# Score matmuls of three small attentions issued in pairs, a new order of the front, and the last attention begun inside the stage ahead of it

**Trace summary.** How to read it: one execution, slowest core, us unless ns; L and a number is a source line. 1 busy time by engine, 2 the same in 40 slices (tenths; PEclk the granted TensorE clock), 3 DMA queues, 4 the chain that set the end, 5 groups by cost and what they waited for, 6 DMA issues and landing times.

```text
span 550.6 us, 15198 instructions
## 1 busy us (share of the span) xinstructions
PE 519.7 (94%) x6427; PEld 363.7 (66%) x6427; DVE 325.7 (59%) x672; ACT 300.3 (55%) x511; POOL 124.2 (23%) x217
## 2 busy tenths in 40 slices
PE   3999999889999999889999999999979999999997
PEld 2666567546665666435776767676556657999996
DVE  4455475276666665768999999998146685011011
ACT  0356566676656565358887777877714412432221
POOL 5203602644333333340000000000060043000004
PEclk9999999999999999999999999999999998999999
DMA  8914620805554453820000000000080001798823
GB/s 325 402 45 162 228 92 9 284 8 149 146 158 138 147 155 99 301 83 2 4 3 4 4 2 4 3 4 4 2 307 1 1 2 39 240 353 271 309 90 95
DMA packets 35074, 64.37 MB, mean 117 GB/s; under 512 B 3296, under 2 KB 24800, under 8 KB 34624
## 3 DMA queue, kind: packets, MB, share of 16 engines
q1 hardware_dynamic: 34480, 62.35, 34.3%
q0 software_dynamic: 384, 1.05, 0.6%
q10 hardware_dynamic: 144, 0.01, 0.0%
HBM read 59.40 MB, written 4.00 MB: 115 GB/s over the span
## 4 chain that ended last, share of the span: by engine, by line
PE 84%; DVE 8%; POOL 2%; DMA 2%; ACT 2%; issue 2%; SPq 0%; POOLq 0%; DVEq 0%; ACTq 0%
PE ps L1342 14%; PE ps L1612 10%; PE ps L1743 9%; PE ps L1711 8%; PE ps L1757 7%; PE ps L1626 7%; PE ps L1935 6%; PE ps L1443 4%; PE ps L1317 2%; PE ps L1456 2%; PE ps L1469 2%; PE ps L1423 2%; DVE region L1119 1%; DMA ctx64T<-in_ctx64T 1%; PE ps L1367 1%
## 5 line engine op out<-in xcount | busy, mean ns | idle before, releaser
L1119 DVE TENSOR_REDUCE region<-ps 128x1 f32<-128x512 f32 x192 | 124.1, 687 | 17.9 <-PE ps L1711 17.9
L807 ACT ACTIVATE region<-ps 128x1024 f32<-128x1024 f32 (+1 forms) x112 | 105.9, 963 | 19.7 <-PE ps L1743 19.2
L1711 PE MATMUL ps<-ctx_kT,region 96*32 96x512 bf16 x768 | 82.0, 383 | 2.5 <-DVE region L1119 1.8
L1743 PE MATMUL ps<-region,ctx_kT 98*32 98x512 bf16 x832 | 72.5, 381 | 0.6 <-ACT region L785 0.4
L1757 PE MATMUL ps<-region,ctx_v 128*32 128x128 f32 (+1 forms) x1664 | 70.2, 272 | 0.0
L1612 PE MATMUL ps<-region 128*128 128x512 f16 x264 | 62.9, 379 | 0.3 <-DMA region<-in_moe 0.3
L1757 PEld LDWEIGHTS ps<-region,ctx_v 128*32 128x32 f32 (+1 forms) x1664 | 56.7, 109 | 9.4 <-issue 0.3
L857 ACT ACTIVATE region<-ps,ctx_v 128x128 f32<-128x128 f32 x88 | 25.2, 369 | 60.8 <-PE ps L1342 60.8
L502 POOL TENSOR_TENSOR region<-region 128x512 f32<-128x512 f32 x33 | 38.2, 1157 | 64.7 <-ACT region L734 63.3
L1626 PE MATMUL ps<-region 128*128 128x256 bf16 x384 | 47.2, 273 | 0.9 <-DVE region L1066 0.9
L1626 PEld LDWEIGHTS ps<-region 128*128 128x128 bf16 x384 | 37.4, 98 | 12.3 <-DVE region L1066 1.5
(11 more groups left out here) (230 smaller groups left out, 839.9 us busy)
## 6 DMA issues: line engine op xcount, KB each, us to landing
region<-in_w SPq DMA_DIRECT2D x15, 1024.0 KB, 8.5
region<-in_ctxT SPq DMA_DIRECT2D x8, 1601.0 KB, 7.9
region<-gates SPq DMA_DIRECT2D x30, 256.0 KB, 3.4
ctx_kT<-in_w SPq DMA_DIRECT2D x7, 1024.0 KB, 7.3
region<-in_moe SPq DMA_DIRECT2D x33, 192.0 KB, 2.4
attn_weights<-in_wall SPq DMA_DIRECT2D x1, 2152.0 KB, 21.9
slots_x<-zeros SPq DMA_DIRECT2D x1, 1408.0 KB, 10.5
ctx_v<-in_b2row SPq DMA_DIRECT2D x1, 1024.0 KB, 4.6
```

The source lines that it names most:

```text
L807: act.activation(probs[u % NP_][:, 0:512 * n_keys], ps[:, pr:pr + n_keys, :].rearrange("p b n -> p (b n)"), ACT.Exp).then_inc(mq["exp"], 1)
L1119: ins = dve.tensor_reduce(mp[g % 2][:, j // 3, j % 3:j % 3 + 1], bank(4 + n % 2), AX.X, ALU.max)
L1711: ins = pe.matmul(ps[32 * i:32 * i + 32, at, :], QT[0:KQ, b, h + i // 2, 32 * (i % 2):32 * (i % 2) + 32], kT[0:KQ, b, 512 * c:512 * c + 51 ...
L1743: ins = pe.matmul(ps[32 * c:32 * c + 32, 2 * (u % 2) + i, :], kT[0:KQ2, b, k * P + 32 * c:k * P + 32 * c + 32], QT[0:KQ2, b, 8 * r:8 * r + ...
```

**Timings so far.**

| what | us |
|---|---|
| median of 3 runs (lowest to highest) | 552.4 (551.25 to 553.91) |
| the profiled execution's own time | 552.53 |
| its span, first to last instruction | 550.6 |

**Reference program.**

```
x = x + L0_xattn(layernorm(x), ctx)   # causal mask leaves only the first 64 context tokens of each batch
x = x + L0_attn(layernorm(x))         # 16 heads of 16; k and v come from a 64-wide latent
x = x + L0_ffn(layernorm(x))          # 32 experts, top 4 by sigmoid, and a shared one
x = x + L1_xattn(layernorm(x), ctx)   # 16 query heads over ONE k and v of width 16, all 1601 tokens
x = x + L1_attn(layernorm(x))         # causal, 16 heads of 16, then layernorm(x + out)*gamma + beta
x = x + L1_ffn(layernorm(x))          # 8 experts, top 1
```

**Modification.**

1. `unit_scores(g)` becomes `pair_scores(g)` for even g: it waits until DVE has read both units of the pair before (banks 4 and 5), writes the two masks, and then issues the matmuls of both units, r = 0 and r = 1 in turn within each (m, b2). The wait on `at["sc"]` is raised by 2 at the end, so DVE sees both units at once.
2. The order of the calls for "0x" and "0a" on all engines is written anew (PE, ACT, DVE, POOL, and the table HEADS). Among others `kv_project(0)` moves ahead of the second pair, `kv_project(3)` and `(4)` ahead of the first pair of "0a", and more of the last batches' key work moves behind the gate logits.
3. Second cross attention: 15 chunks of maxima instead of 13 ahead of the loop, three of the six query transposes moved from the loop to between chunks 9 and 13 (EARLY_TURNS), and `keep_clock(7, 7)` removed.
4. "1a": its first half is normed on DVE between `add_out(1)` and `add_out(3)`, transposed on PE directly behind the last `values`, and its k and q are projected between `turn_out(15)` and `project_out(3)`; the second half's norm, k and q come behind the first two pairs. `keep_clock(10, 1)` becomes `keep_clock(2, 1)`.

```diff
-            return min(CH * NH, CH + 3 * (u + 1), 20 + -(-CH * (u + 1) // HS))
-        QUERY_TURNS = {(0, s_): (1 + s_ // 2, s_ % 2) for s_ in range(2 * TT - 2)}
+            return min(CH * NH, CH + max(2, 3 * (u + 1)), 20 + -(-CH * (u + 1) // HS))
+        EARLY_TURNS = {10: (1, 0, 2), 11: (1, 1, 3), 13: (2, 0, 1)}
+        QUERY_TURNS = {(0, 0): (2, 1), (0, 1): (3, 0), (0, 2): (3, 1)}
...
-            def unit_scores(g):
-                n, h, t, r = unit(g)
+            def pair_scores(g):
+
+                n, h, t, _ = unit(g)
                 head_done("Q", n, h)
                 head_done("K", n, h)
-                if g >= 2:
-                    pe.wait_ge(at["z"], g - 1)
+                if g:
+                    pe.wait_ge(at["z"], g)
                 masked = CFG[n][0]
                 if masked:
                     if g == 0:
                         pe.wait_ge(cb_in, 16)
-                    pe.matmul(bank(4 + g % 2), ident_b, mask_b, start=True, stop=False, skip_group_check=True)
-                rr = slice(64 * r, 64 * r + 64)
+                    for r in range(2):
+                        pe.matmul(bank(4 + r), ident_b, mask_b, start=True, stop=False, skip_group_check=True)
                 for m in range(C):
                     for b2 in range(2):
-                        q0 = (2 * t + b2) * T
-                        ins = pe.matmul(ps[64 * b2:64 * b2 + 64, 4 + g % 2, m * 256:(m + 1) * 256],
-                                        q_T[rr, m, q0:q0 + T], k_Tm[rr, m, :, q0:q0 + T],
-                                        start=not masked, stop=True, skip_group_check=True)
-                ins.then_inc(at["sc"], 1)
+                        for r in range(2):
+                            q0 = (2 * t + b2) * T
+                            rr = slice(64 * r, 64 * r + 64)
+                            ins = pe.matmul(ps[64 * b2:64 * b2 + 64, 4 + r, m * 256:(m + 1) * 256],
+                                            q_T[rr, m, q0:q0 + T], k_Tm[rr, m, :, q0:q0 + T],
+                                            start=not masked, stop=True, skip_group_check=True)
+                ins.then_inc(at["sc"], 2)
...
-            maxima(2 * TT, chunks_by(-1))
+            for n in range(2 * TT, chunks_by(-1)):
+                maxima(n, n + 1)
+                if n + 1 in EARLY_TURNS:
+                    turn_queries(*EARLY_TURNS[n + 1])
             pe.wait_ge(mq["qf"], TT)
-            keep_clock(7, 7)
             rows(0)
...
             values(NH * HS - 1)
+            pe.wait_ge(mq["exp"], NH * HS)
+            norm_turn("1a", 0)
             turn_out(NH - 1)
+            keep_clock(2, 1)
+            k_project("1a", 0)
             turn_y(NB - 1)
+            q_project("1a", 0)
             project_out(TT - 1)
-            keep_clock(10, 1)
-            pe.wait_ge(mq["exp"], NH * HS)
             pe.wait_ge(mq["x"], TT)
-            norm_turn("1a", 0)
+            pair_scores(16)
+            v_project("1a", 0)
+            unit_turn(16)
+            pair_scores(18)
             norm_turn("1a", 1)
-            q_project("1a", 0)
-            k_project("1a", 0)
...
```

More of the change, by code:

```diff
@@ L634, in _ @@
             q_out("0x", 0)
[L635 removed]
+            v_out("0x", 0)
             unit_exp(0)
@@ L781, in _ @@
             act.activation(exp_warm[:], xnT[:, 0, 0:1], ACT.Exp)
+            for turn in EARLY_TURNS.values():
+                queries_turned(*turn)
             def row(g):
@@ L1009, in _ @@
             unit_max(11)
+            k_out("0a", 1)
             unit_subtract(11)
@@ L1154, in _ @@
                     outputs(u // HS - 1)
-            for t in range(TT - 1):
-                add_out(t)
+            add_out(0)
+            add_out(1)
+            norm_stats("1a", 0)
+            add_out(2)
+            norm_scale("1a", 0)
             outputs(NH - 1)
-            add_out(TT - 1)
-            norm_stats("1a", 0)
+            k_out("1a", 0)
+            add_out(3)
             norm_stats("1a", 1)
-            norm_scale("1a", 0)
-            norm_scale("1a", 1)
-            k_out("1a", 0)
-            k_out("1a", 1)
             unit_max(16)
@@ L1511, in _ @@
-            unit_values(1)
-            unit_scores(6)
+            norm_turn("0x", 1)
+            kv_project(0)
+            unit_turn(0)
+            pair_scores(2)
+            unit_values(0)
+            unit_turn(1)
+            q_project("0x", 1)
+            unit_turn(2)
+            unit_values(1)
+            pair_scores(4)
+            v_project("0x", 1)
             unit_turn(3)
             unit_values(2)
-            kv_project(0)
+            kv_turn(0)
+            pair_scores(6)
@@ L1547, in _ @@
[L1547 to L1560 removed]
+            kv_project(3)
+            y_turn("0x", 1)
+            lat_project("0a", 0)
+            kv_turn(3)
@@ new lines, in _ @@
+            o_project("0x", 1)
+            k_project("0a", 0)
+            q_project("0a", 0)
+            kv_project(4)
+            pair_scores(8)
+            norm_turn("0a", 1)
+            kv_turn(4)
+            v_project("0a", 0)
+            lat_project("0a", 1)
+            pair_scores(10)
+            unit_turn(8)
+            k_project("0a", 1)
+            q_project("0a", 1)
+            unit_values(8)
+            unit_turn(9)
+            v_project("0a", 1)
+            pair_scores(12)
@@ L1561, in _ @@
+            unit_turn(10)
+            unit_values(9)
+            keys_turn(0, 1)
             unit_turn(11)
-            unit_scores(14)
             unit_values(10)
             unit_turn(12)
-            unit_scores(15)
-            keys_turn(2, 1)
-            v_project("0a", 1)
+            pair_scores(14)
             unit_values(11)
             unit_turn(13)
-            kv_turn(3)
+            keys_turn(1, 0)
+            y_turn("0a", 0)
             unit_values(12)
-            y_turn("0a", 0)
+            kv_project(5)
@@ L1628, in down @@
                 ins.then_inc(m0["down"], 1)
+            kv_turn(7)
+            keys_turn(5, 0)
+            up(0, (0,))
             keys_turn(5, 1)
-            kv_turn(7)
-            up(0, (0,))
             keys_turn(6, 0)
```

272 lines of the change are left out of this document (113 added, 159 removed).

**After the run.** Run time went down by 3.5%.

| what | us |
|---|---|
| median before, beside the change (4 runs, 551.25 to 553.91) | 552.83 |
| median of the change (4 runs, 532.91 to 533.74) | 533.33 |
| span of the profiled execution | 531.1 |

The ratio is 0.965, with an interval of 0.962 to 0.968: 3.5% faster, 19.5 us. The sum was 5.4 us too small.

The account below looks back on a forecast made before the run. PE's own list was taken as the schedule (84% of the chain that ended last). Gains of 4.8 (front), 1.9 (second cross attention's start) and 7.4 (last attention) sum to 14.1: 552.5 to 538.4 us, range 534.5 to 543.5.

Parts of the forecast that it names:

- The sum: Whole kernel: front 4.8, cross attention start 1.9 and last attention 7.4 give 14.1 us gained, so 538.4 us.
- Pairs: Front and last attention: row halves overlap, each pair saves 0.98 us; 6.9 us in the front, 3.9 in the last attention.
- The rule on PSUM: Score pairs: tiling speeds up TensorE but not PSUM reading, which may become the bottleneck; pairs would then give less.
- the first rival: Gaps between pairs: DVE's drain shows, PE waits 0.4 us at each of nine, 3.6 us back, 542.0; chance 0.20.
- The front's tail: Last `o_project` of "0a" to the gates: of 5.9 us gained, POOL's late root and splits leave 4.8 at the gates.
- The walk: New lists stepped through with profiled durations; in the front, PE waits some 1.5 us and `o_project` ends at 95.2.
- The clock taken as unchanged: Start and stretch to the dispatch: the forecast's terms held no gain there, 0 us each.
- The third rival: Gate chain and 458 to 460 us: POOL does not bind (+2), half-clock stretch goes away (+1.5), 534.9 us; chance 0.08.
- the range's low end of 534.5: Whole kernel: lower edge of the range that leaves out two in ten, which reached to 543.5 us.
- Start of the second cross attention: Chunks and query turns around `rows(0)` and first loop steps: 1.9 us gained, bounds 0 and 2.6.
- The last attention: "1a": first pair 8.8 us earlier, `o_add` 8.1, last `values` 7.4, the term taken; bounds 5 and 8.5.
- One turn now lies behind `o_project`: End of the last attention: charge of 0.6 us, partly hidden, taking the gain from 8.1 at `o_add` to 7.4.

Follow-up runs that it names:

- e3: Kernel after, with the masked pairs of "0x" and "1a" issued unit after unit, each mask ahead of its own matmuls: 542.14 us, 9.0 slower.
- e2: Kernel after, with the last attention's norms, projections, copies and POOL calls in the old order, its scores still in pairs: 543.43 us, 10.3 slower.
- e6: Kernel after, with POOL's `norm_root("m0", 1)` moved ahead of `split_keys(4)`: 536.75 us, 3.6 slower.
- e7: Kernel after, plus 22 matmuls on zeros at the start, 16 before the first projection and six before the second: 530.55 us, ratio 0.960.
- e9: Kernel of e7, with six keep-clock matmuls in place of two ahead of the last top-1 mask wait before the dispatch: 530.87 us, ratio 0.963.
- e4: Kernel after, with unit scores, lists and bank table of "0x" and "0a" as in the kernel before: 540.88 us, 7.7 slower.
- e1: Kernel after, with the second cross attention's start as before (13 chunks ahead, six query turns in the loop, `keep_clock(7, 7)` back): 535.72 us, 2.6 slower.

**Why the forecast fell short.**

The prediction's steps, in its order, with the gain that each got.

**Pairs: right, 0.98 us each.** The full forecast for the pairs of the front, -7.4 at the end of `o_project` plus 1.5 of waiting, was 5.9; measured 6.2, with 1.7 of idle time. e3 prices eight pairs at 9.0 us by the medians, and four and four at 4.75 and 4.4 in its profile, somewhat over 0.98 each. The pairs of "0a" have no run of their own; in the chain of the kernel after their 16 records take 0.95 to 1.07 us. The rule on PSUM that the prediction weighed, from "TensorEngine Tiling (Array Packing)", section "Performance Considerations", in the Trainium skill, did not bind in this order: PE's longest wait for `unit_subtract` in the last attention is 0.31 us. In e2's order a wait in the same chain took 1.62 us, on the exponentials. So the first rival is not wrong about the machine; the fillers kept it away.

**The front's tail: this step failed.** "[T]he root comes about 1.5 us behind its input", and "It takes back about 1 us." The root was not late, and from the end of `o_project` to the gates nothing was taken back: 18.16 us against 18.39. The walk let `split_keys(4)` wait for key transposes until about 94.8. It waited for none and started at 92.47, as soon as POOL had finished `split_keys(3)`. (The split stood ahead of the root in POOL's list before the change as well; there it had ended 2.65 us before the root's input was ready.) At 94.8 it holds the root back by more than a microsecond, at 92.47 by nothing. The rest follows from it: `split_keys(6)` was to start at 104.8, 9.6 behind the end of `o_project` (95.2), and started at 102.22, 8.4 behind it. The term was 4.8; from the first scores to the gates the gain was 6.5. e6 shows that the order of these two calls matters, the other way round: the root first made that stretch 2.4 us longer, 1.0 to 2.4 of it by the exchange.

**The clock taken as unchanged: not priced, 2.3 us.** 1.1 us came at the start and 1.2 ahead of the dispatch, both at places where the profile before runs at half rate: at the start `q_project` took 3.75 us before and 2.86 after, ahead of the dispatch eight matmuls took 3.51 and 1.89. The third rival had the second of them, at +1.5, with a chance of 0.08 since it was tied to another event; the range's low end of 534.5 left it out. Neither is plainly the change's own work. At the start the instructions up to `q_project` are the same in both kernels, and from the first projection to the first scores the profiles with the new front took 11.0 to 13.8 us (e6 and e2 the ends, e7 and e9 with their warmed PE left out), the old front 13.5, 13.4 and, in e4, 11.5. So the start varies between profiles by more than the 1.1, and the order of the front does not set it. Ahead of the dispatch the dip was in both profiles of the kernel before, in e2's and e7's, and in none of the other nine. That it is rarer after the change is what these show; why is open. The executions without a trace point the same way: the mean granted clock is 0.987 to 0.997 in 25 of the kernel before, 18 of them at 0.993 or less, and 0.996 or 0.997 in all eight of the kernel after. The time does not follow that mean, though (the kernel before took 549.99 us at 0.993 and 552.86 at 0.996), so it gives no price.

**Start of the second cross attention: right.** 1.9 forecast, 2.0 in the profile and in e1's once the clock is taken out; 2.6 by e1's median, 1.5 to 1.7 by its two executions at a mean granted clock of 0.996 or more.

**The last attention: right in mechanism, one sign wrong.** 7.4 forecast, 8.4 measured. The first pair came 9.1 earlier where 8.8 was forecast. "One turn now lies behind `o_project` (+0.6, partly hidden)": that turn, unit 22's, had stood ahead of it before, so its 0.6 had to be credited at `o_add` first and then charged. The prediction only charged it. With the credit the forecast reads 8.7 at `o_add` and about 8.1 at the end, against 9.2 and 8.4.

**The rest.** The experts between the gates and the cross attention gave 0.4. Profiles of kernels that share this code differ there by as much (from the first down projection to the cross norm 100.4 to 101.5), so it counts as noise.

By terms: the front 2.8 too small (1.1 clock at the start, 0.3 on the path, 1.3 in the tail, the rest rounding), the last attention 1.0, dispatch 1.2, cross start 0.1, experts 0.4, and -0.1 behind the dispatch. That is the 5.4. Some 3.9 of it come from waits that did not happen (0.3 and 1.3) and from the clock (2.3), none from the price of a pair.

**What to carry to other kernels.**

Two score units that use the two halves of the rows of the array run beside each other for nothing only while no full-array matmul stands between them: put the masks of both ahead, and put work that waits for neither (projections, key work) between one pair and the next, since in the last attention the pairs without those fillers gave 1.4 us, and with them the overlap is worth 4.4. When a step of a hand-walked schedule hangs on a queue being 2 us late, forecast it both ways, since the walk is no better than that; and when an instruction moves past a mark, credit it on one side as you charge it on the other. And price the stretches of half clock that you see: they cost 0.9 to 1.6 us each here, and an unrelated change may be timed with or without them.

**What was not expected of the hardware.**

- Matmuls on zeros raise the granted clock. With 22 of them at the start, k and q of the first attention took 1.99 and 1.97 us in place of 3.78 (1.2 GHz throughout) and 2.86 (full clock only up to 15.5 us), that is they ran at 2.4 GHz, and the kernel gained 2.6 us (e7). The Trainium skill, "TensorE: Matmul & The Clock Gate", Part 1, has the rule behind it, that activity releases the throttle, and that the moment varies from run to run; the trace agrees with both.
- Behind the start, short stretches at a lowered clock turned up in seven of the thirteen profiles, at four places: ahead of the dispatch, in the transposes and projections of e2, ahead of `rows(0)` in e1, and at `kv_project(7)` in e4 and e6. Each cost 0.9 to 1.6 us. PE's waits just ahead of them were 1.43 us (e6) and less. In e1, e2 and e4 the code around the place is that of the kernel before, whose own profiles have no dip there.
- The best kernel of this study is e7, 530.55 us, 22 us below the kernel before.
